# Moving groups of row maxima behind batch 1's projections, with a new order of the first weights and of the tail

## The edit

Stage A: the lists of the first nine chunks are written out. Chunks 2 to 7 share one list of passes, tiles 4 to 7 of x are transposed into the LoRA ring's banks, and their copies stand behind the high half of chunk 4. The early weight pieces (now in the order wo, k, v, q, gate) get buffers and semaphores of their own and are loaded and split some steps sooner. Middle: ten groups of row maxima leave the last step ahead of batch 1's projections; the first twelve units take five groups instead of four. The rows of maxima of tile 1 are sent behind all of batch 1's loads. Tail: the output product of tile 1 goes behind the last weighing, the high halves of experts 6 and 7 are made on ScalarE, VectorE's list is reordered, and expert 7 is split one step later.

```diff
-        STAGE_EARLY = [at(140 * K, KC * D), BEB[:, 0:KC * P], BEB[:, KC * P:KC * P + KC * HD], at(132 * K, KC * D),
-                       BEB[:, KC * P + KC * HD:KC * P + KC * HD + KC * NE]]
+        STAGE_EARLY = [at(132 * K, KC * D), at(160 * K, KC * P), at(162 * K, KC * HD), at(140 * K, KC * D),
+                       at(163 * K, KC * NE)]
...
-        main = [("T", tt) for tt in range(TT)] + [("m", *t) for t in j_hf] + [("o", *t) for t in j_hf]
+        main = [("T", tt) for tt in range(4)] + [("m", *t) for t in j_hf] + [("o", *t) for t in j_hf]
...
-        ring_lora = Ring(S, "lora", banks(4, 2, 2), range(4, N_HU))
+        ring_lora = Ring(S, "lora", banks(4, 2, 2), [4, 5, ("T", 4), ("T", 6)] + list(range(6, N_HU)))
...
-        places = [((TT, i), 2) for i in range(1, 5)] + [((TT + 1, i), 4 if i == 4 else 3) for i in range(5)]
+        places = [((TT, i), 2) for i in range(1, 5)] + [((TT + 1, 0), 2), ((TT + 1, 1), 4)]
         places += [(("p", i), 6) for i in range(len(proj[1]))]
-        places += [(("u", u, i), 1) for u in range(NU) for i in range(4)]
+        places += [(("u", u, i), 2 if u < 12 and i == 1 else 1) for u in range(NU) for i in range(4)]
...
-        early_piece_at = {63: [0], 64: [1, 2], 65: [3], 66: [4]}
+        early_piece_at = {59: [0], 60: [1, 2], 62: [3], 63: [4]}
...
+        EARLY_Q = 14
+        early_lines = [(0, 2), (0, 3), (1, 2), (1, 3), (2, 2), (2, 3), (3, 2), (3, 3), (4, 2), (0, 4), (4, 3), (1, 4),
+                       (5, 2), (2, 4), (5, 3), (3, 4), (0, 5), (4, 4), (1, 5), (5, 4), (2, 5), (0, 6), (3, 5), (1, 6),
+                       (4, 5), (2, 6), (5, 5), (3, 6), (0, 7), (4, 6), (1, 7), (5, 6), (2, 7), (3, 7), (4, 7), (5, 7)]
...
-                        if n == 1 and b:
-                            minus_max_rows(1)
                     qk_load(mine[-1])
-                    if b == 0:
-                        minus_max_rows(0)
+                    minus_max_rows(b)
...
+                for at_line, (i, n) in enumerate(lines):
+                    if at_line == 2 and qq == 11:
+                        w_high(4)
+                    if at_line == 2 and qq == 13:
+                        w_high(5)
                     line(i, n)
...
+                if qq in (12, 14):
+                    for tt in range(qq - 8, qq - 6):
+                        x_high(tt)
...
+            expert_high(NE - 2)
             for s in range(LEAD + 1, STEPS_D):
...
+                if s == LEAD + 1:
+                    expert_high(NE - 1)
...
             c_residual(0)
-            c_moments(1)
             a_low(LEAD)
             d_in(0)
-            c_residual(1)
+            c_moments(1)
             divide(2 * TT - 1)
             t_low("D", 0, ring_tail, ("TD", 0))
+            c_residual(1)
             d_in(1)
             gate(0)
             split_expert(NE - 2)
-            split_expert(NE - 1)
...
+                if s == LEAD + 1:
+                    split_expert(NE - 1)
...
                 if u == LEAD_AT + 2:
                     out_product(0)
-                if u == LEAD_AT + 4:
-                    out_product(1)
-                if u == NU + 1:
-                    a_transposes(LEAD)
                 if 1 <= u <= NU:
                     weigh(u - 1)
+                if u == NU:
+                    a_transposes(LEAD)
+                    out_product(1)
```

More of the change, by code:

```diff
@@ L380, in tail_ring @@
             return ring_lead if key in ring_lead.index else ring_tail
-        pieces = [("q", I["w_q"], KC * D, QW), ("k", I["w_k"], KC * P, KW), ("v", I["w_v"], KC * HD, VW),
-                  ("wo", I["w_o"], KC * D, WOW), ("gate", I["w_gate"], KC * NE, GW),
+        pieces = [("wo", I["w_o"], KC * D, WOW), ("k", I["w_k"], KC * P, KW), ("v", I["w_v"], KC * HD, VW),
+                  ("q", I["w_q"], KC * D, QW), ("gate", I["w_gate"], KC * NE, GW),
                   ("base", I["w_base"], KC * D, BW), ("router", I["w_rl"], KC * RN, RW), ("lorab", I["lora_b"], D, LBW),
@@ L399, in stage @@
             if i < N_EARLY:
-                return STAGE_EARLY[i], S("stage"), N_EARLY, None
+                return STAGE_EARLY[i], S(f"stage_{pieces[i][0]}"), 1, None
             q = i - N_EARLY
@@ L426, in sandwich @@
         first_lines += [(NCH - 2, 1), (NCH - 1, 1)]
+        EARLY_Q = 14
+        early_lines = [(0, 2), (0, 3), (1, 2), (1, 3), (2, 2), (2, 3), (3, 2), (3, 3), (4, 2), (0, 4), (4, 3), (1, 4),
+                       (5, 2), (2, 4), (5, 3), (3, 4), (0, 5), (4, 4), (1, 5), (5, 4), (2, 5), (0, 6), (3, 5), (1, 6),
+                       (4, 5), (2, 6), (5, 5), (3, 6), (0, 7), (4, 6), (1, 7), (5, 6), (2, 7), (3, 7), (4, 7), (5, 7)]
+        assert sorted(early_lines) == [(i, n) for i in range(NCH) for n in range(2, 8)]
         def line_count(i, n):
@@ L431, in line_count @@
                 return first_lines.index((i, n)) + 1
+            if n < 8:
+                return len(first_lines) + early_lines.index((i, n)) + 1
             first = n - n % 2
@@ L550, in _ @@
                     load_codes(n + 2)
+            sp.wait_ge(S("w_low"), N_HU - 3 - 4)
+            for i in (0, 1, 2):
+                load_piece(i)
             ring_main.wait_full(sp, ("u", 9, HF - 1))
             load_piece(N_EARLY)
-            sp.wait_ge(S("w_low"), N_HU - 4)
-            for i in range(N_EARLY):
+            sp.wait_ge(S("w_low"), N_HU - 1 - 4)
+            for i in (3, 4):
                 load_piece(i)
@@ L603, in _ @@
                 for tt in range(2, TT):
-                    if tt == TT - 1:
-                        load_piece(NW + 2)
                     minus_max_rows(tt)
@@ L609, in _ @@
                         sp.dma_start(BEB, broadcast(I["b_e"], P)).then_inc(S("b_e_in"), 16)
-            for i in range(NW + 3, NW + NE):
+            for i in range(NW + 2, NW + NE):
                 load_piece(i)
@@ L683, in w_high, with x_high @@
                 high(hu_weight(n, 0), WB[n % 8].rearrange("p (k o) -> p k o", k=2), 1.0, S("w_high"))
+            def x_high(tt):
+                pair = ("T", tt - tt % 2)
+                ring_lora.wait_full(act, pair)
+                high(XT[0][:, :, P * tt:P * tt + P], ring_lora.at(pair)[:, tt % 2, :].rearrange("p (k t) -> p k t", k=KC), 1.0,
+                     S("At_high"))
             def x_deviation(tt):
@@ L695, in _ @@
                 p, q = qq // 4, qq % 4
-                chain = [(i, n) for i in range(NCH) for n in duo(p)] if p else first_lines
-                for i, n in chain[q * len(chain) // 4:(q + 1) * len(chain) // 4]:
+                if p == 0:
+                    lines = first_lines[3 * q:3 * q + 3]
+                elif p < 4:
+                    lines = early_lines[3 * qq - 12:3 * qq - 9]
+                else:
+                    chain = [(i, n) for i in range(NCH) for n in duo(p)]
+                    lines = chain[q * len(chain) // 4:(q + 1) * len(chain) // 4]
+                if qq == 8:
+                    for tt in range(4, 8):
+                        x_deviation(tt)
+                for at_line, (i, n) in enumerate(lines):
[3 more added lines that the diff above has]
+                        w_high(5)
                     line(i, n)
[L699 to L702, removed]
                 if q == 1 and p > 3:
@@ L705, in _ @@
                         w_high(n)
+                if qq == 2:
+                    lora_high()
                 if qq == 3:
[L707 to L713, removed]
+                    for tt in range(4):
+                        x_deviation(tt)
+                if qq == 6:
+                    for tt in range(4):
+                        t_high("A", tt, ring_main, ("T", tt))
+                if qq in (12, 14):
+                    for tt in range(qq - 8, qq - 6):
+                        x_high(tt)
                 for _, j, hf in inner_at.get(qq, []):
@@ L826, in _ @@
                                          ACT.Exp).then_inc(ring_sc.free(key), 1)
-                for i in range(4):
-                    minus_max_all(("u", u, i))
+                    for i in (2 * half, 2 * half + 1):
+                        minus_max_all(("u", u, i))
                 if u == LEAD_AT:
@@ L831, in _, with expert_high @@
                         a_high(t)
+            def expert_high(e):
+                slot, loaded, count, _ = stage(NW + e)
+                act.wait_ge(loaded, 16 * count)
+                high(EW[e][0], slot.rearrange("p (k d) -> p k d", k=KC), WSCALE, S("expert_high_act"))
             deviation("C", "y", 0, EPS * WSCALE ** 2)
@@ L976, in piece_low @@
                 dve.wait_ge(S("piece_high"), i + 1)
+                if i == N_EARLY:
+                    dve.wait_ge(S("piece"), N_EARLY)
                 if isinstance(dst, list):
@@ L987, in add_lora, with x_low @@
                 V.tensor_tensor(v, ring_lora.at(n), v, ALU.add).then_inc(ring_lora.free(n), 1)
-            for n in duo(0):
-                warp(n)
-            for qq in range(4 * STEPS_A):
+            def x_low(tt):
```

(81 more changed lines are left out.)

## The computation

```python
x = x + _layernorm(_L0_attn_ref(_layernorm(x), ...))  # A: 4-bit weights, q + k + v, o, gated MLP, all with LoRA
x = x + _layernorm(_L0_ffn_ref(_layernorm(x), ...))   # B: base product + 8 sparsemax-weighted LoRA experts ("mixture")
x = x + _layernorm(_L1_attn_ref(_layernorm(x), ...))  # C: 32 heads of 16, one k/v head, ALiBi, causal softmax, Wo
x = x + _layernorm(_L1_ffn_ref(_layernorm(x), ...))   # D: top 2 of 8 experts, relu, mean
# x is (2, 512, 512): 2 batches of 4 tiles of 128 tokens
def _dequant(codes, scales):
    w = NF4[codes].reshape(O, I // 64, 64) * scales[:, :, None]
# C: scores = q k^T / 4 + alibi; probs = softmax(scores); attn = probs @ v; attn @ Wo
```

## Baseline

| what | value |
|---|---|
| time, median of 3 | 820.67 us (818.62 to 821.53) |
| the profiled execution's own time | 820.43 us |
| its span in the trace | 818.6 us |
| TensorE busy | 736.6 us (90%) |
| VectorE busy | 610.6 us (75%) |
| ScalarE busy | 415.8 us (51%) |
| TensorE busy in 60 to 100 us | 39.91 of 40 us |
| TensorE, VectorE busy in 480 to 500 us | 18.83, 13.52 of 20 us |
| TensorE busy in 620 to 640 us | 19.08 of 20 us |
| groups of row maxima: products L1510, masks L1511, reductions L1119 x176 | 72.2, 53.7, 107.7 us |
| granted clock in 420 to 450 us | 0.81 of full |

### Its profile

The page is one execution under the profiler, slowest core; times in us unless marked ns, Lnnn a source line. Parts: engine busy times, 40 slices in busy tenths (PEclk is TensorE's granted clock), DMA queues, the critical chain, the costliest instruction groups (busy, mean ns, idle before and its releaser), DMA issues.

```text
span 818.6 us, 10552 instructions
## 1 busy us (share of the span) xinstructions
PE 736.6 (90%) x4046; PEld 346.8 (42%) x4046; DVE 610.6 (75%) x1072; ACT 415.8 (51%) x572; POOL 5.6 (1%) x18
## 2 busy tenths in 40 slices
PE   0559999999999799999779899999898999999996
PEld 0324444444444355554545335333234444444442
DVE  7987989999973666654688677667958686666766
ACT  7998999999983411111101444545661332232322
POOL 0100000000000000000000000000000000000000
PEclk9979999999999899999869999999998999999998
DMA  9952212312514202008022902000440000000000
GB/s 331 256 145 73 80 65 77 104 52 72 142 44 159 102 2 28 1 17 140 4 27 58 206 2 104 2 2 1 155 155 1 1 14 14 1 13 14 14 14 26
DMA packets 22937, 55.59 MB, mean 68 GB/s; under 512 B 4312, under 2 KB 11800, under 8 KB 20616
## 3 DMA queue, kind: packets, MB, share of 16 engines
q1 hardware_dynamic: 22312, 51.89, 21.8%
q0 software_dynamic: 576, 3.03, 1.5%
HBM read 49.38 MB, written 5.54 MB: 67 GB/s over the span
## 4 chain that ended last, share of the span: by engine, by line
PE 70%; DVE 15%; ACT 8%; DMA 3%; issue 3%; SPq 1%; DVEq 0%; ACTq 0%
PE psum L1342 39%; PE psum L1551 7%; ACT arena L662 6%; PE psum L1510 4%; PE psum L1633 4%; DVE arena L1119 3%; DVE arena L910 3%; PE psum L1474 3%; PE psum L1593 3%; PE psum L1618 2%; ACT arena L648 2%; PE psum L1333 2%; PE psum L1511 1%; DVE arena L1183 1%; PE psum L1620 1%
## 5 line engine op out<-in xcount | busy, mean ns | idle before, releaser
L1342 PE MATMUL psum<-arena 128*128 128x512 f16 (+3 forms) x1984 | 385.7, 352 | 2.6 <-DVE arena L910 1.5
L1342 PEld LDWEIGHTS psum<-arena 128*128 128x128 f16 x1984 | 178.3, 98 | 204.7 <-issue 6.7
L662 ACT ACTIVATE arena<-arena 128x1024 f32<-128x1024 f32 x174 | 171.1, 1059 | 5.2 <-DVE arena L928 5.1
L1119 DVE TENSOR_REDUCE arena<-psum 128x1 f32<-128x512 f32 (+3 forms) x176 | 107.7, 638 | 41.6 <-PE psum L1511 40.0
L825 ACT ACTIVATE arena<-psum 128x1024 f32<-128x1024 f32 x80 | 80.5, 1023 | 73.4 <-PE psum L1620 36.9
L648 ACT ACTIVATE arena<-psum 128x512 f16<-128x512 f32 (+1 forms) x74 | 39.8, 568 | 138.0 <-PE psum L1333 63.1
L910 DVE SCALAR_TENSOR_TENSOR arena<-psum,arena 128x512 f16<-128x512 f32 (+1 forms) x74 | 45.9, 642 | 69.0 <-ACT arena L648 68.9
L1510 PE MATMUL psum<-arena 80*128 80x128 f16 (+3 forms) x256 | 72.2, 322 | 10.0 <-DVE arena L1119 7.9
L859 ACT ACTIVATE arena<-arena 128x512 f32<-128x512 f32 x64 | 45.4, 720 | 60.5 <-DVE arena L1266 60.4
L1551 PE MATMUL psum<-arena 128*128 128x512 f16 (+1 forms) x370 | 75.6, 356 | 0.0
L1333 PE MATMUL psum<-arena 128*128 128x128 f32 x160 | 26.0, 308 | 42.9 <-DVE arena L970 29.8
(11 more groups left out here) (103 smaller groups left out, 661.9 us busy)
## 6 DMA issues: line engine op xcount, KB each, us to landing
arena<-in_w_e SPq DMA_DIRECT2D x8, 1024.0 KB, 4.9
arena<-in_codes_gu SPq DMA_DIRECT2D x14, 512.0 KB, 4.2
arena<-in_codes_attn SPq DMA_DIRECT2D x8, 512.0 KB, 11.0
arena<-in_x SPq DMA_DIRECT2D x4, 1024.0 KB, 8.7
arena<-q_half SPq DMA_DIRECT2D x32, 128.0 KB, 4.7
arena<-in_codes_down SPq DMA_DIRECT2D x7, 512.0 KB, 5.0
arena<-in_scales_down SPq DMA_DIRECT2D x14, 256.0 KB
q_half<-arena SPq DMA_DIRECT2D x16, 128.0 KB, 1.9
```

The costliest lines, as they stand in the source:

```text
L662: nc.scalar.activation(WB[n % 8], WB[n % 8], ACT.Prelu, bias=bias, scale=scale, alpha=slope).then_inc(S("line"), 1)
L1119: V.tensor_reduce(MX[:, tt, h:h + g], ring.at(key)[:, 0:g * w].rearrange("p (g w) -> p g w", g=g), AX_X, ALU.max).then_inc(ring.free(key), 1)
L1342: ins = mm(dst, l, r, start=(i == 0), stop=(i == len(pairs) - 1))
```

## Measured

The edit saved 0.95% of the run time.

The kernel with the change took 812.63 us (median of 6 runs, 809.44 to 815.13), against 820.65 us before (6 runs, 818.62 to 822.19). The ratio is 0.9905, 95% interval 0.9885 to 0.9925: 7.8 us less. The profiled run took 814.46 us (span 812.7 us), the second longest of its six.

The account below looks back on a forecast made before the run. TensorE was taken to bound most of the kernel, busy 736.6 of 818.6 us. Terms of 2.9 + 2 + 3.4 + 0.5, about 9 us off 820.67, gave 812.0 us, range 805 to 819.

Parts of the forecast that it names:

- a start worth 2.9 us: Start: first products wait for ScalarE's list, now without four tile copies and one code pass ahead; 2.9 us faster.
- a middle worth 2: Middle: ten groups fewer start batch 1's projections 8.0 us earlier, about 6 us come back in the units; net 2 us.
- a tail worth 3.9: Tail: moved output product fills TensorE's gap and a moments step leaves VectorE, 3.4 us; ScalarE's expert copies, 0.5 us.
- from 60 to 100 us TensorE is busy 39.9 of 40, so all of it reaches the end: Behind the start: TensorE has almost no idle time there, so all of the start's 2.9 us reaches the end.
- the groups cost 6 us again in the units: Units: ten moved groups are paid again, 0.72 us of TensorE and 0.61 of VectorE each; about 6 us come back.
- the 0.6 forecast: Units: VectorE spends 0.61 us on one group of row maxima, part of the about 6 us paid again.
- the prediction's case for a slower kernel: Unit 2 waits some 6 us for tile 1's maxima, fuller units cost 9.6, start stalls: 823 us; chance of slower 0.10.
- The 4.6 us that the prediction read for the gap: Tail: TensorE's gap from the weighing's end at 613.07 to the next transposes at 617.66, filled by a 2.59 us product.

## Review

### Why the prediction was right in total and wrong in its terms

The prediction forecast 812.0 us (805 to 819), from a start worth 2.9 us, a middle worth 2 and a tail worth 3.9; 812.63 was measured. That the total came out is luck: the start and the middle, forecast 4.9 us faster, measured 2.8 slower, and the tail and a part without a term measured 14.1 us where 3.9 were forecast. Each part put alone on the kernel before gave, by the ratio of its times to those of the kernel before, and by the difference of the medians:

| part | forecast, us | measured alone by the ratio, us (95%) | by the medians, us |
|---|---|---|---|
| new order of the first chunks | -2.9 | +2.1 (+0.5 to +3.7) | +3.5 |
| early weight pieces sooner | none | -7.0 (-8.4 to -5.6) | -6.2 |
| ten groups of maxima moved | -2 | +0.7 (-0.9 to +2.4) | +1.6 |
| new tail | -3.9 | -7.1 (-8.5 to -5.8) | -6.5 |
| all, as made | about -9 | -7.8 (-9.4 to -6.2) | -8.0 |

**The main cause.** The change took the kernel from 820.65 to 812.63 us, and the gain is two closed gaps of TensorE and the clock that had fallen behind them. At the entry of stage B TensorE stood 5.07 us, because five weight pieces were split just then, from the landing of the last of them on, which held VectorE until 276.5 us; loading and splitting them sooner, with a semaphore each, alone took 7.0 us off. Ahead of the first expert tile it stood 3.1 us while an output product was already done; with the product placed behind the last weighing, and the orders of VectorE and ScalarE around it, 7.1 us came off. The start gave 2.1 us of this back when put alone.

**The start (forecast 2.9 us faster, measured 2.1 slower): the wrong step was to follow one chain, and its size was wrong too.** The forecast was that the first product waits for ScalarE's list, made shorter by four tile copies and one code pass. ScalarE's list was the chain that ended last in the trace before. It became 6.8 us shorter (the copy was reached at 46.3 us instead of 53.1), as four passes and not one left it. That the first product came 3.0 us sooner with the new start alone, close to the 2.9, is luck: what set it was another input of the same product, the LoRA factors' return from device memory. This had one microsecond to spare before: first used at 49.05 us, their product added by 52.0, ScalarE at its copy at 53.1. With the new start alone the factors came at 46.65 and ScalarE stood 3.6 us at its copy; in the trace of the whole change they came at 49.97, it stood 6.9 us, and the first product began 1.8 us later than before. With the factors returned in two parts, the needed third first, ScalarE's wait fell to 0.4 us and the first product of the whole change came 7.2 us sooner; the gain over the kernel before rose from 7.8 to 11.4 us, by 3.6, which is no more than its uncertainty, while the same edit did nothing to the kernel before (818.7 against 819.1). That the landing bound the first product of the new order is shown by the traces; what it cost the end is known only roughly.

**The step "from 60 to 100 us TensorE is busy 39.9 of 40, so all of it reaches the end" did not hold.** The stretch was full in the order before. With the new start alone, and the first product 3.0 us sooner, TensorE waited 5.1 us in three places behind it, for the second chunk and for the banks that the last x tiles held; the last product of that group began 3.1 us later than before, and stage B's first mixture product 3.4 us later. With the factors in two parts the first product came 5.4 us sooner than before, and the last of that group only 1.7.

**The entry of stage B (no term at all).** The diff loads and splits five weight pieces sooner, and the prediction read no row there. With the pieces alone moved the kernel took 814.43 us against 820.59, 7.0 less by the ratio; the closed gap of 5.1 us and 2.1 us of clock behind it (ten products 2.32 us instead of 3.87, four transposes 0.60 instead of 1.12) account for that. A line of the page before would have pointed to it: in the slices of the clock, the fourteenth drops to 8 between slices of 9.

**The middle (forecast 2 us, measured none).** With the ten groups alone moved, the 8 us ahead of the projections came nearly as sized: the first score was 7.6 us sooner. The forecast that the groups cost 6 us again in the units was too small; all of it came back, and the last score began 1.3 us later. The fuller units lost 0.7 us each, close to the 0.6 forecast; what was missed is that the first three units lost 5.9 us (the lead fell from 7.4 to 1.5). There the row of maxima of tile 1, now sent behind all loads, was waited for by 2.0 us, as the prediction's case for a slower kernel named (it gave 6), and up to 5.0 us went to a lower clock where up to 1.7 went before. That these two are the early loss is read from the rows and was not tried separately.

**The tail (forecast 3.9 us, measured 7.1): the mechanism was right, and the clock behind the gap had no term.** The forecast was that an output product moved behind the last weighing fills a gap of TensorE. It did, and the wait ahead of the first expert tile fell from 3.1 to 0.2 us. The 4.6 us that the prediction read for the gap holds two groups of transposes; TensorE idled 3.1 us at its end. With a later wait of 0.9 us the waits that went are 3.8 us, about the forecast. What it left out is the clock: the next 24 products took 5.12 us behind the gap (granted clock 0.59) and 3.04 without it (1.00), and the transposes ahead of them 0.5 us longer, 2.6 us in all. These make 6.4 of the 7.1 us.

What stays open: by the ratios the four parts add up to 11.3 us and the whole gave 7.8, by the medians they add up to 7.6 and the whole gave 8.0, so whether the parts lose by being together is not known. In the traces the start cost more in the whole change, where the factors came at 49.97 us and stage A ended 7.1 us later, than alone, where they came at 46.65 and A ended 2.8 us later; the two differ by 4.3 us. That would fit a loss, but the whole change was profiled in a long execution (814.46 us), the landing in the others is not known, and each part's interval is some 3 us wide, so that the 3.5 us between the two sums hardly exceed the noise. Why the factors came 3.3 us apart in two runs of one order is open too. Nor was it tried apart which of the pieces' sooner loads, own semaphores and sooner splits closed the gap at the entry of stage B, or which of the tail's reorderings weighs most.

### What to carry to other kernels

Before an order is changed to shorten the chain that ended last, look up when every other input of its end arrives: the gain stops at the second latest, and here that was a transfer with 1 us to spare. A gap of TensorE is dearer than its length: the two closed here, of 5.1 and 3.1 us, brought 7 us each with what was reordered around them, in part because the work just behind them had run at little more than half the clock (0.56 and 0.59 granted). When a total comes out as forecast, put its parts on the kernel one by one all the same; here one of the four had the wrong sign, one came to nothing that can be measured, and one, worth 7 us, was missing.

### What the runs showed of the hardware

Ten products behind a 5.07 us gap of TensorE took 3.87 us, and 2.32 us without the gap; four transposes 1.12 and 0.60. The granted clock between 275 and 286 us was 0.69, a mix of the levels of 1.2 and 2.4 GHz. The Trainium skill's page "TensorE: Matmul & The Clock Gate" (Part 1) says that the slow level is the default, and that activity releases it; the rows agree: the granted clock was 0.56 from 281.0 to 285.4 us, over the transposes and products just behind the gap, and 1.00 from 285.4 to 297.0, with TensorE busy throughout both.

The six transfers that return the LoRA factors (1.8 MB) took up to 18.2 us each from issue to landing in the trace after (up to 11.2 before), while the DMA engines were busy 0.78 to 1.05 of the time between 30 and 50 us with chunk codes as well; their first use came at 46.65 and 49.97 us in two runs of the same order. The page "DMA: Bandwidth & Descriptors" of the Trainium skill (Queues, rings and completion order) says that each DMA engine takes turns between the queues that have work, packet by packet. That fits a transfer that is slowed by another queue's codes, but no run here took the codes away.
